# Graph attention, logits stage: halves of a head added on GpSimd, bucket registers loaded once in eight groups, one bf16 copy of the offsets

## What was changed

In `logits` GpSimd adds columns 0 to 7 of each head of `bent` to columns 8 to 15, in place, six groups behind its other work; VectorE's reduction reads the 8 columns that are left and runs one group later than before. TensorE loads the bucket numbers of eight groups (16 registers) at once instead of two (4 registers). `rel` is kept as bf16 alone, written once, where GpSimd wrote it as bf16 and as float32; the stages behind read the bf16 copy, and the maxima stage, where it is run, makes a float32 copy first.

```diff
-        t.rel = sb("rel", [P, pl.ST])
+        t.rel = sb("rel", [P, pl.ST], BF16)
...
-    def __init__(self, nc, engine, name, row, most):
-        self.nc, self.engine, self.row, self.most = nc, engine, row, most
-        self.registers = [engine.alloc_register(f"{name}{k}") for k in range(2 * Q)]
+    def __init__(self, nc, engine, name, row, most, groups=2):
+        self.nc, self.engine, self.row, self.most, self.groups = nc, engine, row, most, groups
+        self.registers = [engine.alloc_register(f"{name}{k}") for k in range(groups * Q)]
 
     def of_group(self, i, u):
-        if u % 2 == 0:
-            self.engine.load(self.registers, self.row[0:1, ds((i * W + u) * Q, 2 * Q)])
+        if u % self.groups == 0:
+            self.engine.load(self.registers, self.row[0:1, ds((i * W + u) * Q, self.groups * Q)])
         return [self.nc.s_assert_within(
-            self.engine.snap(self.registers[(u % 2) * Q + q]), 0, self.most,
+            self.engine.snap(self.registers[(u % self.groups) * Q + q]), 0, self.most,
...
-                                                rel_bf[:, u, j:j + 1].to_broadcast([P, P]),
+                                                t.rel[:, ds((i * W + u) * J + j, 1)].to_broadcast([P, P]),
...
-                bucket_of = OfUnits(nc, pe, "bucket", t.unit_bucket, pl.NT - 1)
+                bucket_of = OfUnits(nc, pe, "bucket", t.unit_bucket, pl.NT - 1, W)
...
-                    wait_used(pool, rel_spread[u], i)
-                    nc.gpsimd.tensor_tensor(rel_bf[:, u, :], half[:, u, pl.ID:J * H2:H2],
+                    nc.gpsimd.tensor_tensor(t.rel[:, ds(col, J)], half[:, u, pl.ID:J * H2:H2],
                                             t.tile_base[:, ds(col, J)],
                                             ALU.subtract).then_inc(rel_ready[u], 1)
-                    nc.gpsimd.tensor_tensor(t.rel[:, ds(col, J)], half[:, u, pl.ID:J * H2:H2],
-                                            t.tile_base[:, ds(col, J)],
-                                            ALU.subtract)
...
-                staggered(pool, N_IT, [(0, node_in_bucket), (0, keep_line)], W)
+                def fold(i, u):
+                    pool.wait_ge(bent_ready[u], i + 1)
+                    low, high = (bent[:, u, :].rearrange("p (k d) -> p k d", d=HD)[:, :, k:k + HD // 2]
+                                 for k in (0, HD // 2))
+                    nc.gpsimd.tensor_tensor(low, low, high, ALU.add).then_inc(folded[u], 1)
+
+                staggered(pool, N_IT, [(0, node_in_bucket), (0, keep_line), (6, fold)], W)
...
                 def head_bends(i, u):
-                    dve.wait_ge(bent_ready[u], i + 1)
+                    dve.wait_ge(folded[u], i + 1)
                     wait_used(dve, logit_ready[u], i)
-                    v.tensor_reduce(bends[:, u, :], bent[:, u, :].rearrange("p (k d) -> p k d", d=HD),
+                    v.tensor_reduce(bends[:, u, :], bent[:, u, :].rearrange(
+                                        "p (k d) -> p k d", d=HD)[:, :, 0:HD // 2],
                                     AX.X, ALU.add).then_inc(bends_ready[u], 1)
...
-                staggered(dve, N_IT, [(4, add_half), (5, bend), (6, head_bends), (7, add_line)], W)
+                staggered(dve, N_IT, [(4, add_half), (5, bend), (7, head_bends), (8, add_line)], W)
```

More of the change, by code:

```diff
@@ L1085, in logits @@
         half = sb("half", [P, W, J * H2])
-        rel_bf = sb("rel_bf", [P, W, J], BF16)
         away = sb("away", [P, 2, J * P], BF16)
@@ L1095, in logits @@
                    "logit_ready"))
+        folded = sems("folded")
         rel_ps = [t.psum[:, u % 4, :] for u in range(W)]
@@ L1295, in maxima @@
         spread = sb("spread", [P, U, H * P])
+        rel = sb("rel_m", [P, ST])
+        rel_wide = sem("rel_wide")
         new_up = sb("new_up", [P, ST])
@@ L1361, in _ @@
                 with dve.If(wide):
+                    v.tensor_copy(rel[:, :], t.rel[:, :]).then_inc(rel_wide, 1)
+                    dve.wait_ge(rel_wide, 1)
                     def tile_maxima(i):
@@ L1365, in tile_maxima @@
                             wait_used(dve, spread_ready[u], i)
-                            v.tensor_scalar(barred[:, u, :], t.lane[:, :], t.rel[:, ds(tile, 1)], NEG,
+                            v.tensor_scalar(barred[:, u, :], t.lane[:, :], rel[:, ds(tile, 1)], NEG,
                                             ALU.not_equal, ALU.mult).then_inc(barred_ready[u], 1)
@@ L1406, in take_off @@
                             wait_used(dve, one_turned[u], i)
-                            v.tensor_scalar(one[:, u, :], t.lane[:, :], t.rel[:, ds(i * U + u, 1)],
+                            v.tensor_scalar(one[:, u, :], t.lane[:, :], rel[:, ds(i * U + u, 1)],
                                             None, ALU.is_equal).then_inc(one_ready[u], 1)
```

## The program it belongs to

```python
h = jnp.maximum(_layernorm(x, axis=-1), 0.0)
# gnn(node_features=h, edge_features, src, dst, ...)
ni = node_features[src]
nj = node_features[dst]
hidden = ni @ ni_w.T + ni_b + (nj @ nj_w.T + nj_b) + (edge_features @ e_w.T + e_b)
hidden = jnp.where(hidden >= 0, hidden, NEG_SLOPE * hidden)
hidden = hidden.reshape(E, HEADS, HEAD_DIM)
attn_logits = jnp.einsum('ehd,hd->eh', hidden, attn_proj)
seg_max = jax.ops.segment_max(attn_logits, src, num_segments=N_NODES)
ex = jnp.exp(attn_logits - seg_max[src])
denom = jax.ops.segment_sum(ex, src, num_segments=N_NODES)
attn_scores = ex / denom[src]
messages = jnp.concatenate([nj, edge_features], axis=-1) @ msg_w.T + msg_b
messages = messages.reshape(E, HEADS, HEAD_DIM) * attn_scores[..., None]
agg = jax.ops.segment_sum(messages, src, num_segments=N_NODES)
return agg.reshape(N_NODES, HEADS * HEAD_DIM) @ out_w.T + out_b   # x is added to it
```

## Where the time went without the edit

| | before |
|---|---|
| time, median of 3 (lowest, highest) | 2065.92 us (2064.42, 2067.10) |
| time of the profiled execution | 2066.32 us |
| its span | 2064.5 us |
| TensorE busy | 1591.0 us, 77% |
| VectorE busy | 1483.3 us, 72% |
| GpSimd busy | 1155.0 us, 56% |
| ScalarE busy | 793.7 us, 38% |
| 1480 to 1680 us: TensorE, VectorE, ScalarE, GpSimd busy | 177.69, 175.46, 138.47, 52.70 us |

### Profiler output for the unedited kernel

How to read it: one execution, slowest core, us unless ns; L and a number is a source line. 1 busy time by engine, 2 the same in 40 slices (tenths; PEclk the granted TensorE clock), 3 DMA queues, 4 the chain that set the end, 5 groups by cost and what they waited for, 6 DMA issues and landing times. The chain is left out here.

```text
span 2064.5 us, 54951 instructions
## 1 busy us (share of the span) xinstructions
PE 1591.0 (77%) x14343; PEld 1278.0 (62%) x14344; DVE 1483.3 (72%) x3764; ACT 793.7 (38%) x1328; POOL 1155.0 (56%) x1711
## 2 busy tenths in 40 slices
PE   0443888888888888888888864888888854888887
PEld 0212666666666666666666654777777744777776
DVE  2984766666666666666666653888888895888887
ACT  0110334434333444443333433766667631222222
POOL 0000577777777777777777773222222214777775
PEclk9996899999999999999999996999999986999999
DMA  3120565555555555555555544666666627777773
GB/s 98 58 69 1 169 192 187 181 185 184 186 187 185 187 181 191 180 186 186 185 187 185 187 142 118 151 153 154 153 155 154 153 72 192 195 194 194 195 195 101
DMA packets 358292, 330.64 MB, mean 160 GB/s; under 512 B 36058, under 2 KB 304668, under 8 KB 358258
## 3 DMA queue, kind: packets, MB, share of 16 engines
q1 hardware_dynamic: 258402, 188.03, 34.4%
q0 software_dynamic: 37632, 112.05, 15.0%
q10 hardware_dynamic: 62224, 30.16, 5.9%
HBM read 208.06 MB, written 122.44 MB: 160 GB/s over the span
## 5 line engine op out<-in xcount | busy, mean ns | idle before, releaser
L850 POOL DMA_INDIRECT sorted_rows<-rows,place x784 | 784.1, 1000 | 250.3 <-issue 167.7
L955 PE MATMUL psum<-w_edge,feat_t 128*128 128x256 f32 x1568 | 477.9, 386 | 0.0
L900 ACT COPY rows<-psum 128x1024 f32<-128x1024 f32 x196 | 198.4, 1012 | 572.9 <-DMA sorted_rows<-rows,place 475.4
L961 PE MATMUL psum<-windows,dst_hot_t 128*128 128x256 bf16 x2352 | 395.5, 276 | 0.0
L1513 PE MATMUL psum<-wm,one_s 128*128 128x136 f32 x1792 | 268.2, 293 | 58.8 <-DVE one_s L1531 29.4
L961 PEld LDWEIGHTS psum<-windows,dst_hot_t 128*128 128x128 bf16 x2352 | 227.2, 97 | 128.1 <-issue 0.6
L1498 POOL TENSOR_TENSOR wm<-msg,wm 128x512 f32<-128x512 f32 x224 | 235.8, 1057 | 116.5 <-ACT wm L1476 60.6
L1513 PEld LDWEIGHTS psum<-wm,one_s 128*128 128x128 f32 x1792 | 225.0, 192 | 101.9 <-issue 99.0
L955 PEld LDWEIGHTS psum<-w_edge,feat_t 128*128 128x128 f32 x1568 | 236.5, 188 | 10.8
L1016 DVE TENSOR_TENSOR place<-place_f,pad_off 128x4 int32<-128x4 f32 x196 | 32.2, 164 | 289.7 <-DMA sorted_rows<-rows,place 288.2
L1172 POOL TENSOR_TENSOR rel_bf<-half,tile_base 128x4 bf16<-128x4 f32 x224 | 44.7, 199 | 317.2 <-DMA half<-sorted_rows 317.2
(11 more groups left out here) (176 smaller groups left out, 2757.0 us busy)
## 6 DMA issues: line engine op xcount, KB each, us to landing
half<-sorted_rows SPq DMA_DIRECT2D x448, 140.0 KB, 2.7
feat<-in_edge_attr SPq DMA_DIRECT2D x195, 256.0 KB
msg<-sorted_rows ACTq DMA_DIRECT2D x224, 128.0 KB, 3.5
msg<-sorted_rows SPq DMA_DIRECT2D x224, 128.0 KB, 3.4
windows<-dst_table SPq DMA_DIRECT2D x196, 128.0 KB, 2.1
sorted_rows<-rows,place POOLq DMA_INDIRECT x784
dst_table<-bm_out SPq DMA_DIRECT2D x50, 128.0 KB, 1.7
out<-node_a SPq DMA_DIRECT2D x12, 256.0 KB
```

The source lines that it names most:

```text
L850: nc.gpsimd.indirect_dma_start(out=t.rows[:, :], out_offset=bass.IndirectOffsetOnAxis(ap=place[:, u, j:j + 1], axis=0), in_=rows[:, u, j * ...
L900: nc.scalar.copy(rows_view(u), prod_view(u)).then_inc(rows_ready[u], 1)
L955: last = nc.tensor.matmul(to, feat_t[:, u % 2, j * P:(j + 1) * P], t.w_edge[:, :], start=True, stop=not near)
L961: last = nc.tensor.matmul(to, dst_hot_t[:, u % 2, j * P:(j + 1) * P], part, start=False, stop=k == 2)
```

## Forecast, written ahead of the run

The prediction took SyncE's queue of transfer issues to bound the logits stage, unchanged by the edit. Its terms summed to nothing on the path, perhaps 1 us less in the emptying, giving 2065 us, between 2046 and 2070.

## On the chip

Run time stayed within half a per cent, up by 0.20%.

| | before | after |
|---|---|---|
| time, median of 20 runs each | 2064.61 us (2062.42 to 2067.71) | 2068.89 us (2066.28 to 2071.78) |
| ratio of after to before, 95% interval | | 1.0020, 1.0013 to 1.0027 |
| span of the profiled execution | 2064.5 us | 2067.8 us |

The change makes the kernel 4.3 us slower, 0.2%; the interval of the ratio leaves 1 out. In 200 us of the middle of the stage (1480 to 1680 us) VectorE is busy for 186.86 us after the change, where it was 175.46 us, and GpSimd for 111.46 us, where it was 52.70 us. The reduction was halved, and yet VectorE is busy for longer.

The account below looks back on a forecast made before the run.

Parts of the forecast that it names:

- its sign: Whole kernel: 2065 us predicted, with chances of 0.31 for faster, 0.58 for within 0.2%, 0.11 for slower.
- The pace of the stage: Logits stage: SyncE's transfer queue, 0.922 us per issue, 1.84 us per group, sets the pace and the change leaves it.
- The gain if TensorE alone set the pace: Logits stage, case not believed: keeping one register load in four saves about 0.4 us on each of 112 pairs, 45 us.
- wait for offsets where it had waited for registers: Logits stage, TensorE: its waits for register loads, 54.7 us over 101 loads, turn into waits for offsets.
- GpSimd's addition: Logits stage: 256 columns take about 0.55 us, making 0.95 us per group, under the shortest 1.37 us between arrivals.
- the sum: Whole change: nothing on the path, perhaps 1 us less in the emptying of the logits stage.
- more idle time: Logits stage, VectorE: with 0.68 us per reduction before the change, it will have more idle time; no size given.
- The emptying of the stage: End of the logits stage: perhaps 1 us less.
- The strongest way to slower: Logits stage: longer GpSimd program or sixteen-register load makes TensorE 0.1 us late per pair, 11 us, 2077 us; slower: 0.11.

## Afterwards

### Why the prediction was right in its mechanism and wrong in its sign

**The pace of the stage: right.** The prediction was that SyncE's issues of transfers, two for each group of 512 edges at 0.92 us each, set the pace, so that work taken from TensorE and VectorE would turn into idle time. From start to start an issue takes 0.934 us, and two of them are the 1.87 us that a group takes. The rounds of eight groups in the middle of the stage took 14.95 us before and 14.96 us after. With one transfer of the same bytes for each group in place of two, the kernel before took 2005.2 us in place of 2065.3 us, and its rounds 12.74 us. With the reduction halved and nothing added on GpSimd the time was 2066.4 us against 2065.9 us, and what VectorE saved, 0.27 us in each of 224 groups, was found as 61 us more of its idle time. That SyncE's issues hold the middle of the stage is the main cause of the outcome, a change of 0.2% where two busy engines were to be relieved. The 4.3 us of slowdown come on top, and 2.1 us of them are traced to the emptying below.

**The gain if TensorE alone set the pace: wrong.** The prediction said that with TensorE alone at the limit, the change would save 0.4 us in each pair of groups, 45 us. It took the idle time of the weight loads in front of the multiplications, 0.54 us, for the price of a load of registers, and the price for one that does not depend on the number of registers. A load of 4 took 332 ns and one of 16 took 1,107 ns, so the change saves 0.22 us of loading per round of eight groups, where the prediction's price gives 4 x 0.4 = 1.6 us. Nor did TensorE wait for offsets where it had waited for registers, as was forecast: from 1280 to 1680 us its matmuls stood still for 36.0 us in front of loads, where it had been 37.6 us. Where the transfers held nothing back, the changed kernel was 44 us slower than the kernel before (2049.1 against 2005.2 us): the four short loads were nearly covered by queued work, the one long load stopped TensorE's matmuls for 1.15 us in every round without the addition on GpSimd and 1.3 us with it, and the round went from 12.74 to 14.15 us with the long load and the bf16 copy, and to 14.36 us with GpSimd's addition too.

**GpSimd's addition: mis-sized, and its neighbour forgotten.** The estimate was 0.55 us, half of a product of 512 columns; it took 0.72 us. It fits between two arrivals of `half` in the middle of the stage, as forecast. What the sum lacked is VectorE, which was to have more idle time and was busy for 186.9 of 200 us instead of 175.5 us. Its addition of the linear part, 32 columns, went from 0.18 to 0.57 us in the mean, since GpSimd's addition was running when it began: where that ran from 1501.30 to 1502.02 us, VectorE's ran from 1501.47 to 1502.07 us. So VectorE saves 0.27 us in the reduction and loses 0.39 us in the mean, 0.42 us where it never has to wait for work, and there a pair of groups costs it 3.50 us where it was 3.19 us. With the reduction of 256 columns kept and GpSimd's addition taken out, that instruction took 0.18 us again, which shows the cause. By the Trainium skill, page "SBUF — State Buffer", section "SBUF: two separate sides", VectorE and GpSimd share a pair of ports, and an instruction of VectorE with two inputs in SBUF and one of GpSimd that reads SBUF shut each other out for the whole of an instruction. The trace agrees for VectorE, also in that its product with the attention vector, with one input in SBUF, kept its 0.68 us. That GpSimd is held up by VectorE no run here shows.

**The emptying of the stage: the step that failed.** The prediction summed to nothing on the path and "perhaps 1 us less" there, with no working given. When the last transfers have come, SyncE holds nothing, and VectorE and TensorE work off what is left at their own pace; there the 3.50 us of a pair count. The last round and the emptying took 25.58 us in place of 23.45 us, 2.1 us more where 1 us less was forecast; the kernel as a whole was 4.3 us slower. It was 25.66 us with GpSimd's addition but the old register loads, and 24.32 us with the long loads but no addition, where TensorE's stop for the load made VectorE wait 1.69 us in the last round in place of 0.47 us. With the long loads and the short reduction alone it was 22.39 us: that is the 1 us less of the prediction, and it is there only while GpSimd adds nothing. The runs without GpSimd's addition also had VectorE's reduction one group earlier, as in the kernel before, so the two are not told apart. So the sign was lost in a term of 1 us that should have been worked out from durations.

**What stays open.** About 2 us of the 4.3 us. In the one profiled execution of each kernel the first four rounds took 62.03 against 60.05 us, but there single executions of these kernels range from 59.7 to 62.0 us and the long ones are those in which the stage began early, so this does not place the loss. Two candidates were left. The first is the single bf16 copy of the offsets, which all runs but those of the kernel before had and none undid alone. With the register loads undone the ratio to the kernel before was 1.0017, with the addition undone 1.0015, with the reduction halved and no addition 1.0003; set against their last rounds and emptyings (2.2 and 0.9 us longer, 1.1 us shorter), each is 1.3 to 2.2 us slower than that explains, as the whole change is, with intervals of about 2 us. So it is not shown either that each half of the change costs time by itself. The second is TensorE's clock. In the three kernels with two transfers and long loads its granted clock from 1340 to 1680 us was 0.97 to 0.98, with the short loads it was 1.00; over whole executions on one chip it was 0.955 to 0.963 with the long loads and 0.960 to 0.964 with the short ones. In the middle this was covered, and what it cost elsewhere was not measured. The strongest way to slower that the prediction named, a late TensorE and 11 us, had the right instrument and the wrong place: in the middle of the stage the delay was covered.

### What to carry to other kernels

Before work is moved off a busy engine, look at the queues that feed the stage: an issue queue without any idle time, at as many microseconds per group as the stage takes, set the pace here however busy the engines looked, and what an engine saved turned into idle time. Then work out the ends of the stage too, where the queue holds nothing and each engine's own time counts. A load of registers had a price per register here, and four short ones between queued matmuls were cheaper than one long one.

### What the runs showed of the hardware

- A load of registers from SBUF took 332 ns for 4 and 1,107 ns for 16 on TensorE's queue, 65 ns for each more. In the middle of the stage TensorE's matmuls stood still for 1.15 to 1.35 us at each load of 16, and at a load of 4 for 0.37 us, or hardly at all with one transfer for each group.
- Behind some of the stops of 1.3 us TensorE's granted clock fell from 1.00 (2.4 GHz) to the lower level, 1.2 GHz, for a few microseconds. In the changed kernel this was so at 3 of the stops between 1340 and 1680 us: behind those that ended at 1432.42, 1477.38 and 1627.09 us the mean of the next 5 us window (from 1435, 1480 and 1630 us) was 0.78, 0.85 and 0.83. In the kernels with loads of 4, and in those with long loads and one transfer for each group, it was 1.00 from 1340 to 1600 us.
- An addition of VectorE with both inputs in SBUF (128x32) took 0.57 us in place of 0.18 us while GpSimd added 128x256 in 0.72 us. VectorE's reduction of 256 columns (0.40 us beside GpSimd's addition, 0.41 us without) and its product from PSUM (0.68 us) did not change.
- SyncE needed 0.934 us for each transfer of 140 KB with an address from a register, of which the issue itself took 0.543 us. An issue of 280 KB took 0.561 us. Half as many issues for the same bytes made the stage 60.6 us shorter, 366.7 in place of 427.3 us.
